# Criss-cross attention on eight cores: own projection split from the sixth group on, and the first exps' transposes behind the own projection

**Profiler page.** One profiled execution on the slowest core, in us unless ns is written; L12 is line 12 of the kernel. 1 busy time (PEld: TensorE's weight loads), 2 busy tenths in 40 slices (PEclk: granted clock), 3 DMA queues, 4 the chain that ended last, 5 costly groups with the idle time before them and its releaser, 6 DMA issues.

```text
span 506.8 us, 11267 instructions; the slowest of 8 cores (503.8 to 506.8 us)
## 1 busy us (share of the span) xinstructions
PE 477.0 (94%) x3194; PEld 365.0 (72%) x3194; DVE 312.2 (62%) x622; ACT 224.6 (44%) x588; POOL 287.5 (57%) x297
## 2 busy tenths in 40 slices
PE   2799999999999999967999999999999999999997
PEld 1676667676667676625888888888888888888885
DVE  0335555555555555556677777777777777777773
ACT  1445656565656565553344244424442444244410
POOL 1246666666666666383664666466646664666470
PEclk9979999999999999977999999999999999999999
DMA  7998999999999999975285568556855685568222
GB/s 172 310 341 282 295 316 306 324 313 319 312 326 307 300 302 271 331 218 172 83 246 143 158 204 240 147 159 202 241 144 163 201 237 145 167 202 234 99 83 84
DMA packets 26769, 115.29 MB, mean 227 GB/s; under 512 B 3262, under 2 KB 3262, under 8 KB 16606
## 3 DMA queue, kind: packets, MB, share of 16 engines
q1 hardware_dynamic: 26710, 114.57, 73.4%
HBM read 80.94 MB, written 33.55 MB: 226 GB/s over the span
## 4 chain that ended last, share of the span: by engine, by line
PE 82%; ACT 7%; issue 5%; DMA 3%; SPq 1%; DVE 1%; ACTq 0%; DVEq 0%
PE ps_y L971 12%; PE ps_y L973 12%; PE ps_y L972 12%; PE ps_t L927 7%; PE ps_z L919 6%; PE ps_t L961 6%; PE ps_p L905 5%; PE ps_z L946 3%; PE ps_z L944 3%; DMA tiles<-x_rows 3%; PE ps_z L945 3%; ACT probs L524 3%; PE ps_y L859 3%; PE ps_y L858 3%; PE ps_y L860 3%
## 5 line engine op out<-in xcount | busy, mean ns | idle before, releaser
L451 POOL TENSOR_TENSOR x_lo<-tiles,x_hi 128x512 fp32r<-128x512 f32 x64 | 82.5, 1292 | 106.0 <-ACT x_hi L549 105.9
L971 PE MATMUL ps_y<-wv_hi,t_hi 128*128 128x512 f32 x256 | 105.8, 413 | 0.6 <-DVE t_lo L717 0.6
L559 ACT ACTIVATE t_hi<-ps_t 128x512 fp32r<-128x512 f32 x64 | 38.1, 595 | 148.0 <-PE ps_t L961 148.0
L445 POOL TENSOR_TENSOR t_lo<-tiles,t_hi 128x1024 fp32r<-128x1024 f32 x29 | 68.5, 2361 | 60.4 <-ACT t_hi L495 60.4
L973 PE MATMUL ps_y<-wv_hi,t_lo 128*128 128x512 f32 x256 | 100.4, 392 | 0.0
L972 PE MATMUL ps_y<-wv_lo,t_hi 128*128 128x512 f32 x256 | 99.8, 390 | 0.0
L457 POOL TENSOR_TENSOR xb<-tiles,gbv 128x512 f32<-128x512 f32 x64 | 82.5, 1290 | 1.2 <-DVE ost L747 1.2
L747 DVE SCALAR_TENSOR_TENSOR ost<-ps_y,scale,xb 128x512 f32<-128x512 f32 x64 | 48.0, 750 | 45.3 <-PE ps_y L973 43.4
L439 POOL COPY qk_own<-qk_row 64x128 f32<-64x128 f32 x128 | 52.2, 408 | 35.8 <-DVE qk_row L635 23.4
L712 DVE COPY row_lines<-ps_t 128x512 f32<-128x512 f32 x40 | 27.7, 691 | 70.9 <-PE ps_t L927 70.9
L919 PE MATMUL ps_z<-row_lines,joined 128*64 128x512 f32 x256 | 63.8, 620 | 0.0
(11 more groups left out here) (73 smaller groups left out, 831.9 us busy)
## 6 DMA issues: line engine op xcount, KB each, us to landing
tiles<-x_rows SPq DMA_DIRECT2D x31, 1024.0 KB, 9.0
row_sums<-ost SPq DMA_DIRECT2D x64, 256.0 KB, 6.5
tiles<-x_cols SPq DMA_DIRECT2D x16, 1024.0 KB, 9.2
tiles<-row_sums SPq DMA_DIRECT2D x15, 1024.0 KB, 7.8
out<-ost SPq DMA_DIRECT2D x15, 1024.0 KB, 6.0
row_lines<-x_lines SPq DMA_DIRECT2D x15, 512.0 KB, 10.0
row_lines<-x_lines SPq DMA_DIRECT2D x17, 256.0 KB, 9.6
tiles<-x_rows SPq DMA_DIRECT2D x4, 256.0 KB, 8.3
```

Of the source, the lines that this page charges most:

```text
L445: nc.gpsimd.tensor_tensor(own_part(t_lo, g), own_tile(g), f32(own_part(t_hi, g)), ALU.subtract).then_inc(own_lo_ok, 1)
L451: nc.gpsimd.tensor_tensor(x_lo[:, r, :], x_col(c, r), f32(x_hi[:, r, :]), ALU.subtract).then_inc(xcl_ok, 1)
L971: nc.tensor.matmul(bank, t_hi[:, r, l], wv_hi[:, ck, :], start=ck == 0, stop=False)
```

**Old kernel.**

| what | value |
|---|---|
| median of 3 runs (lowest to highest) | 506.41 us (506.34 to 507.11) |
| profiled execution: own time / span of the slowest core (1) | 508.34 us / 506.8 us |
| spans of cores 0 to 7 | 505.9, 506.8, 505.1, 505.4, 504.6, 503.9, 503.8, 504.0 us |
| PE / DVE / ACT / POOL busy | 94% / 62% / 44% / 57% of the span |
| granted TensorE clock from 25 to 31 us, cores 0 to 7 | 0.72, 0.50, 0.72, 0.72, 1.00, 1.00, 1.00, 1.00 |

**Computes.**

```python
# x: (4, 512, 128, 128); Wq, Wk: (64, 512); Wv: (512, 512)
q = einsum('oc,bchw->bohw', Wq, x) + bq
k = einsum('oc,bchw->bohw', Wk, x) + bk
v = einsum('oc,bchw->bohw', Wv, x) + bv
energy_H = einsum('bchw,bciw->bhwi', q, k)          # along a column, i == h masked with -inf
energy_W = einsum('bchw,bchj->bhwj', q, k)          # along a row
attn = softmax(concatenate([energy_H, energy_W], -1), -1)
out = einsum('bciw,bhwi->bchw', v, attn[..., :128]) + einsum('bchj,bhwj->bchw', v, attn[..., 128:])
return gamma * out + x
```

**Modification.** The own projection of groups 3 and 4 is now also one fp32 product, with no `own_high` and `own_low` for them. In turns without row sums the exps' transposes, which only turn g = -1 has among these, are issued behind the own projection and the transposes of x.

```diff
-NATIVE = 3
+NATIVE = 5
...
                 if project:
                     project_other(project)
-                if weigh:
+                if weigh and now:
                     transpose_exps(weigh)
                 if project:
                     turn_x(project, 0, 1)
                     project_own(project)
                     turn_x(project, 1)
+                if weigh and not now:
+                    transpose_exps(weigh)
                 if energy:
                     energies(energy)
```

**Outcome.** The kernel needs nearly the same time, 0.35% less.

| what | before | after |
|---|---|---|
| median of 9 runs (after, the fast 8: 503.86 to 505.99) | 506.35 us | 504.63 us |
| ratio, 95% interval | | 0.9965, 0.9953 to 0.9977 |
| profiled execution: own time / slowest span | 508.34 / 506.8 us | 504.45 / 502.9 us |
| start of the first row sums (L919), cores 0 to 7 | 29.8, 31.3, 29.3, 29.9, 27.9, 27.9, 27.4, 27.7 us | 25.8, 26.1, 26.0, 24.7, 26.4, 26.7, 25.7, 26.3 us |
| spans of cores 0 to 7 | 505.9, 506.8, 505.1, 505.4, 504.6, 503.9, 503.8, 504.0 us | 502.6, 502.4, 500.6, 499.6, 502.3, 502.9, 502.6, 502.8 us |

One of the nine runs (568.73 us) had half of the chip at a lower clock throughout; the ratio leaves such runs out. By the ratio (time after over time before) the kernel is 1.8 us faster (1.2 to 2.4 us).

The account below looks back on a forecast made before the run. TensorE (94% busy) was taken to bound the kernel, so earlier first row sums count; core 1 nets about 4.3 us, but core 4 becomes slowest, so the span falls 2.7 us and time goes from 506.4 to 503.6 us, range 502.0 to 505.3.

Parts of the forecast that it names:

- The gap: Before the first row sums: TensorE on core 1 idles 3.02 us until the exps of group 0 are there.
- its origin: On core 1, ScalarE sat in its high half of group 3, whose tile landed only at 22.12 us.
- the new start of the row sums: After the change, row sums begin at about 26.3 us on core 1 (5.0 us earlier), 27.0 us on core 5.
- The new short wait for the copy of the transposed exps: Ahead of the row sums: ScalarE's copy, within some 1.3 us for the exps' transposes, that copy and the energies.
- The clock: After its gap core 1 ran at 1.2 GHz, eight matmuls taking 3.62 instead of 1.89 us; the change keeps full clock.
- The price of the native products: Own projection of groups 3 and 4: 1.89 us against 12 x 0.12 us split, at most 0.45 us each.
- The sum for core 1: Row sums 5.0 us earlier, less the dearer native products: core 1 nets about 4.3 us.
- The gain of the slowest core: Core 4 becomes slowest at about 504.1 us; the span falls from 506.8 us by 2.7 us.
- The way to slower: DMA queues full, TensorE idles for tiles 3 and 4, loses the clock some 6 us: 507.5 us; slower has chance 0.04.

**Why the prediction was right, and where a term was off.**

**Main cause of the outcome.** The first row sums start earlier on every core, and what follows takes little of that back. ScalarE made the high half of group 3 ahead of the exps of group 0. Its own 1.06 us held the exps up on every core, and on cores 0 to 3 it held them up by another 0.55 to 1.35 us, in which it waited for tile 3 to land. TensorE waited for those exps for 1.69 to 1.75 us on cores 4 to 7 and for 2.2 to 3.0 us on cores 0 to 3, of which 0.84 us stays when the high half is out of the way. Cores 0 to 3 then ran part or all of the next 6 us at the 1.2 GHz level. The change starts the row sums at 24.7 to 26.7 us instead of 27.4 to 31.3 us. In the profiled executions the starts came 4.0, 5.2, 3.3 and 5.2 us earlier on cores 0 to 3 and the ends 3.3, 4.4, 4.5 and 5.8 us; on cores 4 to 7 it was 1.5, 1.2, 1.7 and 1.3 us at the start and 2.3, 1.0, 1.2 and 1.2 us at the end. That ScalarE's order is the cause was shown directly: with nothing changed but that order, the exps ahead of the high half, the row sums began at 26.1 to 27.2 us and the ratio was 0.9956 (0.9938 to 0.9974), against 0.9965 (0.9953 to 0.9977) for the change.

**The gap: right; its origin: right on core 1, another one on cores 4 to 7.** The prediction read the gap on core 1 as the high half's wait for tile 3, which landed at 22.12 us. That holds there. It gave no origin for the gap of 1.70 us on core 5, and there ScalarE waited for no tile: the high half began at 21.75 us, straight behind the copy that ended at 21.73 us. With the high half of group 3 gone or moved behind the exps, and TensorE's order as before, the gap was 0.83 or 0.84 us on every core, so the high half itself was worth some 0.9 us of the gap and the wait for the tile, where there was one, the rest. The prediction put the new start of the row sums at 26.3 us on core 1 and 27.0 us on core 5; they began at 26.07 and 26.74 us. The new short wait for the copy of the transposed exps was foreseen, and was 0.62 us. But the change does one thing twice. With the native products alone the gap was 0.84 us and the ratio 0.9965; with TensorE's new order alone there was no gap there and the ratio was 0.9952 (0.9937 to 0.9968). Together they gave no more than either.

**The clock: right, and its price is now measured.** The prediction said that core 1 ran at the 1.2 GHz level behind its gap and would not after the change. Four cores had the lower clock between 25 and 31 us (granted clock 0.50 on core 1, 0.72 on cores 0, 2 and 3), after gaps of 2.2 to 3.0 us; the four with gaps of 1.7 us kept 1.00. After the change all eight show 1.00 in that stretch. With four useless products in the gap, so that nothing useful came earlier by more than 0.42 us on any core, no core fell there, and the kernel took 506.53 us against 508.01 us in the same session, ratio 0.9972 (0.9959 to 0.9984). That is 1.4 us, where the change brought 1.8 us and ScalarE's order alone 2.2 us by its ratio. So holding the clock may be the larger part of the gain, but the intervals of the three ratios overlap, and the split is not shown. The two levels that the Trainium skill gives in "TensorE: Matmul & The Clock Gate", section "What's actually happening", are 1.2 and 2.4 GHz; the trace agrees, with 3.62 us and 1.89 us for the same eight matmuls.

**The price of the native products: the step held, the term was within its bound.** The prediction said at most 0.45 us for each of the two; 0.30 us each was measured, from the distance between row sums (6.53 us against 6.23 us). The sum for core 1, 5.0 us of earlier start less the dearer products giving 4.3 us, took about 0.35 us each. With ScalarE's order changed instead, that distance stays 6.23 us.

**The gain of the slowest core: mis-sized.** The prediction took 506.8 us as the slowest span before and 504.1 us after, and took the difference, 2.7 us, off the median. Two sizes were wrong. First, the profiled execution of the kernel before was a long one: its own time was 508.34 us, above the highest of the nine timed (507.11 us). In the runs of every kernel here the time lies 1.5 to 1.6 us above the slowest span, so a median of 506.35 us means a slowest span of about 504.8 us, not 506.8 us: 2.0 us too much gain. Second, the slowest span after came out lower than 504.1 us: 502.9 us in the profiled execution, and about 503.1 us by the median. Core 4, which was to be the slowest, ended at 502.3 us, 2.3 us earlier than before. It began its row sums at 26.4 us instead of the 27.0 us worked out for core 5; part of that lies before the change acts, as its first projection started at 8.5 us instead of 9.0 us. Another 1.0 us came between the two stages, for which the prediction had no term: from its last row sums to its first product with v core 4 took 14.4 us instead of 15.4 us, with a granted clock of 0.98 instead of 0.89 from 230 to 250 us. Whether the change does that, or one execution differs from the next, is not shown. The two sizes pull opposite ways, 2.0 us and about 1.0 us. That the forecast of 503.6 us came within 1.0 us of the 504.63 us measured is therefore partly luck; the gain, forecast as 2.8 us, was 1.8 us (1.2 to 2.4 us).

**The way to slower: did not come.** The prediction's danger was that TensorE reaches tiles 3 and 4 before they land. It met no wait for either in any kernel; in the changed one its only waits of over 0.2 us between the first row sums and 43 us are 0.38 to 0.45 us for the exps, as in the kernel before. On core 5 the row stage took as long as before apart from the native products (from the first row sums to the first energies of columns 191.9 us, 191.2 us before), and the stretch from the first product with v to the end took 269.0 us in both. From core to core the stretch from the first row sums to the last changed by -0.8 to +0.8 us, so the 0.6 us of the two products can't be read from one core's total.

**Left open.** Whether TensorE's new order alone, or that order with group 4 left split, is faster than the whole change: their ratios, 0.9952 (0.9937 to 0.9968) and 0.9959 (0.9943 to 0.9974), have intervals that overlap that of the change (0.9953 to 0.9977). That all cores start their row sums within 2 us of each other after the change, and 4 us apart before, was only read from one execution of each.

**What to carry to other kernels.**

On an engine that runs in order, look at what stands ahead of the first item that the busiest engine needs: a preparation for later work, above all one that waits for a load, can hold up an item whose inputs have long been there. Try to put it behind, which cost nothing here, before making the work dearer in order to be rid of it. And take the expected gain from the typical execution: where the profiled one is slower than the timed ones, the slowest span in it isn't the base.

**What was not expected of the hardware.**

- The price of a gap is not its length. On core 1 the gap was 3.02 us and the row sums came 5.2 us earlier without it; on core 5 a gap of 1.70 us had no lower clock behind it, and the row sums came 1.15 us earlier.
- A native fp32 product of 128x128 by 128x256 is two records in the trace: four calls took 1.89 us (x8), eight took 3.72 us (x16).
- Near the end of the row stage TensorE can meet a late load of row lines. Core 1 of the kernel with four useless products waited 1.6 us for it, and core 5 of the kernel with only ScalarE's order changed 2.0 us. Each was the slowest of its execution (506.0 and 504.2 us), though other cores had begun their row sums as late or later. The profiled execution of the kernel before shows 0.3, 1.3 and 0.7 us of this on cores 4, 6 and 7, and that of the changed one none on any core.
